# Selective-scan stage: the y sums collected through TensorE and written by ScalarE, two products moved from GpSimd to VectorE, the convolution split in two

### Which function is being tuned?

```python
x = silu(conv(x @ in_W) + conv_b)                 # 128 channels, L = 56*56
xs = stack([x0, x1, x0[..., ::-1], x1[..., ::-1]])        # x1: transposed image
delta = softplus(dt_W @ dts + dt_b)
h = h * exp(delta * A) + (delta * u) * B          # 16 states a channel, along L
ys = sum_n h * C + xs * Ds                        # four directions
y = ys[0] + flip(ys[2]) + T(ys[1] + flip(ys[3]))
y = layernorm(y) * og + ob
out = y @ out_W + skip_scale * xi
```

### What does the change do?

The addition of a round's sum to `ya` leaves VectorE: TensorE opens the PSUM sum with a matmul that brings in the past `ya` (or, in the first direction, x times Ds), and ScalarE copies the finished sum to `ya`, after its decay 4. Centring becomes a matmul with (identity minus mean), copied out by ScalarE. The skip becomes a matmul with a scaled identity ahead of the output projection, copied out by ScalarE. Silu and the tail's norm go from GpSimd to VectorE, one round later. The constant of delta is added by a matmul of three bfloat16 rows in place of a float32 matmul of 128 rows. The spread of B for the next round is put ahead of the first sum, and the convolution's six matmuls are cut in two halves, with the sum of states 1 and the small matmuls between them.

```diff
 # TensorE
                 def sum_states(T, off, k):
                     pe.wait_ge(p_s, done(PAIRS, T.t(off), 2 * k + 1))
                     if k == 0:
                         pe.wait_ge(yev, done(1, T.t(off - 1)))
+                        passing(pe, "pe")
+                        if T.q(off) == 0:
+                            pe.matmul(Y, Ds_d[:], inputs(T, off), start=True, stop=False)
+                        else:
+                            past, y = gathered(T, off)
+                            pe.matmul(y, ident[:], past, start=True, stop=False)
                     for g in range(NG):
...
-                                       start=(k == 0), stop=(k == NK - 1), tile_position=(0, g * DG))
+                                       start=False, stop=(k == NK - 1), tile_position=(0, g * DG))
...
-                    pe.matmul(S, neg_log[:], ones[:, 0:1].to_broadcast([P, CH]), start=True, stop=False)
+                    pe.matmul(S, neg_log[:], ones_b[:], start=True, stop=False)
...
-                    pe.matmul(M, ones_di[:], ya[:, bass.ds(c * CH, CH)], start=True, stop=True)\
+                    pe.matmul(M, centre[:], ya[:, bass.ds(c * CH, CH)], start=True, stop=True)\
...
-                    pe.matmul(m_ps[0:DM, 0:CH], w_out[:], yg[:], start=True, stop=True).then_inc(l_out, 1)
+                    pe.matmul(m_ps[0:DM, 0:CH], skip_d[:], skip, start=True, stop=False)
+                    pe.matmul(m_ps[0:DM, 0:CH], w_out[:], yg[:], start=False, stop=True).then_inc(l_out, 1)
...
                     prep_z(T, 3)
+                    spread_b(T, 1, 0)
                     sum_states(T, 0, 0)
-                    spread_b(T, 1, 0)
...
                     if T.i == 2:
-                        conv(v1, T.c, range(6), T)
+                        conv(v1, T.c, (0, 1, 2), T)
...
                     sum_states(T, 0, 1)
                     prep_small(T, 3)
+                    if T.i == 2:
+                        conv(v1, T.c, (3, 4, 5), T)
 # ScalarE
+                def add_y(T, off):
+                    act.wait_ge(y_mm, done(NK, T.t(off), NK - 1))
+                    if T.q(off) == 0:
+                        act.wait_ge(l_yc, done(1, T.u * NC + T.chunk(off)))
+                    passing(act, "act")
+                    to, y = gathered(T, off)
+                    act.copy(to, y).then_inc(yev, 1)
...
                     prep_bc(T, 2)
+                    if T.was(2):
+                        sigmoid(v0 + NC + T.c_was)
...
                     decay(T, 0, 4)
+                    add_y(T, -1)
                     prep_delta(T, 2)
...
+                    if T.i == 0:
+                        tail_centre(v, T.c)
...
+                    if T.i == 3:
+                        add_skip(v, T.par())
...
-                    if T.i == 2:
-                        conv(v + NC, T.c)
                     decay(T, 1, 1)
                     carry(T, 3)
                     if T.i == 2:
-                        sigmoid(v + NC)
+                        conv(v + NC, T.c)
 # GpSimd
                     product(T, 6)
-                    if T.i == 1:
-                        tail_norm(v, T.c)
                     product(T, 7)
-                    if T.i == 2:
-                        silu(v + NC, T.c)
 # VectorE
                     scan(T, 1)
-                    add_y(T, -1)
+                    if T.was(1):
+                        tail_norm(v_was, T.c_was)
                     scan(T, 2)
...
                     prep_du(T, 2)
+                    if T.was(2):
+                        silu(v_was + NC, T.c_was)
                     scan(T, 5)
-                    if T.i == 0:
-                        tail_centre(v, T.c)
                     scan(T, 6)
-                    if T.i == 3:
-                        add_skip(v, T.par())
```

More of the change, by code:

```diff
@@ L242, in build @@
             zeroed = sem("zeroed")
+            split = sem("split")
             f_load = [sem("f_load0"), sem("f_load1")]
@@ L647, in build @@
             xc_pad = sb("xc_pad", [P, LP], scope=s)
-            xs = sb("xs", [DM, 2, 8 * WP], scope=s)
+            xs = sb("xs", [P, 2, 8 * WP], scope=s)
             xN = sb("xN", [P, L], scope=s)
@@ L672, in build @@
             neg_ident = sb("neg_ident", [P, P], scope=s)
-            neg_log = sb("neg_log", [P, P], scope=s)
+            log3 = sb("log3", [P, 4], scope=s)
+            log3b = sb("log3b", [P, 3], BF16, scope=s)
+            neg_log = sb("neg_log", [3, P], BF16, scope=s)
+            ones_b = sb("ones_b", [3, CH], BF16, scope=s)
+            centre = sb("centre", [P, P], scope=s)
+            Ds_d = sb("Ds_d", [P, P], scope=s)
+            skip_d = sb("skip_d", [P, DM], scope=s)
             ex = s.enter_context(nc.psum_tensor("ex", [P, 2, 1024], F32))
@@ L688, in __init__, with was @@
                     self.last = a == NC - 1
+                    self.c_was = (self.n - 1) % NC
+                def was(self, i):
+                    return self.n > 0 and (self.n - 1) // NC == i
                 def t(self, off=0):
@@ L725, in state, with gathered @@
                 return hb[:, k, 1:NG * TW + 1].rearrange("p (g c) -> p g c", c=TW)[:, :, 0:CH]
+            def gathered(T, off):
+                q, c = T.q(off), T.chunk(off)
+                p = natural(q, c)
+                if q in (0, 2):
+                    return ya[:, bass.ds(p * CH, CH)], Y
+                return (ya[:].rearrange("p (h w) -> p w h", w=W)[:, bass.ds(p * 8, 8), :],
+                        Y.rearrange("p (w h) -> p w h", h=H))
             @block.sync
@@ L735, in load_skip @@
                     sp.wait_ge(l_bo, done(1, v - 1))
-                    sp.dma_start(xs[:, slot, :], d["xn"][bass.ds(((u + (UNITS - 1)) % UNITS) * DM, DM),
+                    sp.dma_start(xs[0:DM, slot, :], d["xn"][bass.ds(((u + (UNITS - 1)) % UNITS) * DM, DM),
                                                         bass.ds((c * 8 + 1) * WP, 8 * WP)]).then_inc(k_load, 16)
@@ L886, in tail_var, with tail_out @@
                     pe.matmul(M, ones_di[:], ysq[:], start=True, stop=True).then_inc(l_var, 1)
-                def tail_out(v, T=None):
+                def tail_out(v, slot, T=None):
                     m_free(T)
+                    pe.wait_ge(k_load, 16 * v + 16)
                     pe.wait_ge(l_bo, done(1, v - 1))
                     pe.wait_ge(l_yg, done(1, v))
-                    pe.matmul(m_ps[0:DM, 0:CH], w_out[:], yg[:], start=True, stop=True).then_inc(l_out, 1)
+                    skip = xs[:, slot, :].rearrange("p (h w) -> p h w", w=WP)[:, :, 1:1 + W]
+                    pe.matmul(m_ps[0:DM, 0:CH], skip_d[:], skip, start=True, stop=False)
+                    pe.matmul(m_ps[0:DM, 0:CH], w_out[:], yg[:], start=False, stop=True).then_inc(l_out, 1)
                 def m_read(T):
@@ L939, in body @@
                     if T.i == 2:
-                        conv(v1, T.c, range(6), T)
+                        conv(v1, T.c, (0, 1, 2), T)
                     if T.i == 3:
-                        tail_out(v, T)
+                        tail_out(v, T.par(), T)
                     sum_states(T, 0, 1)
                     prep_small(T, 3)
+                    if T.i == 2:
+                        conv(v1, T.c, (3, 4, 5), T)
                 pe.wait_ge(c_load, 32)
                 pe.wait_ge(zeroed, 3)
+                pe.wait_ge(split, 10)
                 with pe.Fori(0, NC) as c:
@@ L983, in _ @@
                 pe.wait_ge(l_ln, done(1, UNITS * NC + (NC - 1)))
-                with pe.Fori(0, NC) as c:
-                    tail_out(c + UNITS * NC)
+                for c in range(NC):
+                    tail_out(UNITS * NC + c, c % 2)
             @block.scalar
@@ L1089, in tail_affine, with tail_centre, add_skip @@
                                    scale=col("onorm_g")).then_inc(l_yg, 1)
+                def add_y(T, off):
[5 more added lines that the diff above has]
+                    act.copy(to, y).then_inc(yev, 1)
+                def tail_centre(v, c):
+                    act.wait_ge(l_mean, done(1, v))
+                    passing(act, "act")
+                    act.copy(yc[:, bass.ds(c * CH, CH)], M).then_inc(l_yc, 1)
+                def add_skip(v, slot):
+                    act.wait_ge(l_out, done(1, v))
+                    act.wait_ge(b_store, 16 * v)
+                    act.copy(bo[:, slot, :], m_ps[0:DM, 0:CH]).then_inc(l_bo, 1)
                 def transpose_x(c):
@@ L1149, in _ @@
                 turns(act, body)
+                add_y(Turn(UNITS, 0, 0), -1)
+                with act.Fori(0, NC) as c:
+                    tail_centre(c + UNITS * NC, c)
                 with act.Fori(0, NC) as c:
@@ L1152, in _ @@
                     tail_rs(c + UNITS * NC)
-                with act.Fori(0, NC) as c:
-                    tail_affine(c + UNITS * NC, c)
+                for c in range(NC):
+                    tail_affine(UNITS * NC + c, c)
+                    add_skip(UNITS * NC + c, c % 2)
```

(55 more changed lines are left out.)

### What does the profiler show before the change?

One profiled execution on the slowest core, in us unless ns is written; L12 is line 12 of the kernel. 1 busy time (PEld: TensorE's weight loads), 2 busy tenths in 40 slices (PEclk: granted clock), 3 DMA queues, 4 the chain that ended last, 5 costly groups with the idle time before them and its releaser, 6 DMA issues. The chain is left out here.

```text
span 25660.6 us, 306440 instructions
## 1 busy us (share of the span) xinstructions
PE 21806.5 (85%) x67164; PEld 7633.5 (30%) x67164; DVE 21746.1 (85%) x14552; ACT 15488.8 (60%) x30387; POOL 19837.6 (77%) x10550
## 2 busy tenths in 40 slices
PE   9999999888888888888888888888888888888888
PEld 3444444322222222222222222222222222222223
DVE  4444444599999999999999999999999999999994
ACT  2222222466666666666666666666666666666665
POOL 0000000399999999999999999999999999999995
PEclk9999999988888888888888888888888888888888
DMA  0000000367776776776776776777677777677765
GB/s 23 20 15 15 16 15 16 70 150 150 151 151 150 151 151 149 152 151 150 151 151 149 151 151 150 150 151 151 150 151 151 150 151 151 149 150 151 151 150 136
DMA packets 2037244, 3202.95 MB, mean 125 GB/s; under 512 B 315720, under 2 KB 2026504, under 8 KB 2026640
## 3 DMA queue, kind: packets, MB, share of 16 engines
q1 hardware_dynamic: 2035344, 3182.87, 57.1%
HBM read 1402.39 MB, written 131.24 MB: 60 GB/s over the span
## 5 line engine op out<-in xcount | busy, mean ns | idle before, releaser
L1233 DVE TENSOR_TENSOR_SCAN hb<-ex,hb 128x898 f32<-128x898 f32 x7168 | 14278.4, 2016 | 356.2 <-ACT ex L998 355.8
L1164 POOL TENSOR_TENSOR prod<-hb,wb 128x896 f32<-128x896 f32 x7168 | 13696.8, 1929 | 781.5 <-DVE hb L1233 616.5
L998 ACT ACTIVATE ex<-wb,A 128x448 f32<-128x448 f32 x14340 | 8545.0, 629 | 4099.5 <-DVE hb L1233 4064.0
L1177 POOL TENSOR_TENSOR hb<-wb 128x896 f32<-128x896 f32 x2688 | 5613.5, 2088 | 0.0
L827 PE MATMUL y_ps<-prod,sum_n 128*32 128x448 f32 x28704 | 3792.3, 607 | 1610.8 <-POOL prod L1164 1610.2
L1243 DVE TENSOR_TENSOR hb<-wb,d_ps 128x1792 f32<-128x1792 f32 (+1 forms) x2689 | 4539.1, 1688 | 208.6 <-PE d_ps L818 208.6
L818 PE MATMUL d_ps<-bcs,sel_b 32*128 32x448 f32 x5378 | 3230.2, 685 | 657.9 <-DVE hb L1243 656.2
L564 POOL TENSOR_TENSOR xh<-xc,rs 128x448 f32<-128x448 f32 x112 | 142.6, 1294 | 4664.7 <-ACT rs L516 4664.7
L532 ACT ACTIVATE pex<-pp 128x448 f32<-128x448 f32 x1400 | 760.4, 543 | 3263.1 <-PE pp L401 3222.5
L603 DVE TENSOR_TENSOR acc<-acc,pex 128x448 f32<-128x448 f32 x1344 | 856.0, 637 | 1745.8 <-ACT pex L532 1735.8
L827 PEld LDWEIGHTS y_ps<-prod,sum_n 128*32 128x32 f32 x28704 | 599.8, 112 | 4100.2 <-POOL prod L1164 3221.3
(11 more groups left out here) (163 smaller groups left out, 23337.6 us busy)
## 6 DMA issues: line engine op xcount, KB each, us to landing
wb<-st SPq DMA_DIRECT2D x14368, 112.0 KB, 2.3
wb<-scratch_bc SPq DMA_DIRECT2D x3588, 336.0 KB, 5.7
scratch_bc<-bcs SPq DMA_DIRECT2D x898, 56.0 KB, 6.6
xc_pad<-scratch_xn SPq DMA_DIRECT2D x34, 841.0 KB, 10.1
xc_pad<-scratch_xn SPq DMA_DIRECT2D x34, 840.8 KB, 13.4
xg<-in_x SPq DMA_DIRECT2D x9, 3136.0 KB, 10.2
scratch_xn<-xnp SPq DMA_DIRECT2D x8, 3364.0 KB, 9.6
xs<-scratch_xn SPq DMA_DIRECT2D x231, 116.0 KB, 2.6
```

The costliest lines, as they stand in the source:

```text
L998: ins = act.activation(ex[:, s % 2, 512 * i + 63 * (1 - i):512 * i + 63 * (1 - i) + CH], wb[:, T.par(off), DL + g, :], ACT.Exp, scale=A[:, ...
L1164: pool.tensor_tensor(prod[:, s % 4, :, :], state(k)[:, g:g + 2, :], wb[:, T.par(), CN + k:CN + k + 1, :].to_broadcast([P, 2, CH]), ALU.mult)\
L1177: pool.tensor_tensor(state(k)[:, g:g + 2, :], wb[:, T.par(), DU + g:DU + g + 2, :], wb[:, T.par(), b:b + 1, :].to_broadcast([P, 2, CH]), A ...
L1233: dve.tensor_tensor_scan(o, a, o, 0.0, ALU.mult, ALU.add).then_inc(h_s, 1)
```

### What were the times without the change?

| | |
|---|---|
| median of 3 runs | 25664.48 us (25663.56 to 25668.66) |
| profiled execution | 25662.41 us, span 25660.6 us |
| TensorE busy | 21806.5 us, 85% |
| VectorE busy | 21746.1 us, 85% |
| GpSimd busy | 19837.6 us, 77% |
| ScalarE busy | 15488.8 us, 60% |
| granted TensorE clock, mean | 0.872 |

### What happened to the run time?

The edit saved 1.6% of the run time.

The changed kernel takes 25264.68 us, the median of 4 runs (25242.05 to 25267.14), against 25666.57 us (25663.56 to 25669.48) for the kernel before on the same chip: ratio 0.9841, 95% interval 0.9824 to 0.9859, 402 us less. The forecast was 25125 us with a range of 24900 to 25430 us.

The account below looks back on a forecast made before the run. VectorE and GpSimd were taken to share the scan stage's bound. Of VectorE's 0.81 us a round relief, 0.6 us was expected to arrive: 896 x 0.6 = 540 us, hence 25125 us, range 24900 to 25430 us.

Parts of the forecast that it names:

- VectorE's relief: VectorE in the scan stage: loses 1001.5 us, gains some 275 us of silu and norm; about 725 us less, 0.81 a round.
- the earlier delta: Delta chain on TensorE: with three bfloat16 rows delta comes over a microsecond earlier, paying for ScalarE's copy ahead of it.
- ScalarE's brake: ScalarE gets about 0.8 us a round more and is already late between decays 5 and 6; 0.6 of 0.81 us arrives.
- both engines bound the stage: Scan stage: the bound is shared; GpSimd is busy 21.55 us of a 22.97 us round, and VectorE is as full.
- The round of 22.97 us: Scan stage before the change: GpSimd's 7141 products in 20500 us are 892.6 rounds, so a round takes 22.97 us.
- the room above GpSimd's own work: GpSimd without silu and norm keeps 21.55 us a round, so no round can shrink by more than about 1.4 us.
- the fetch of ya costs what the constant did: TensorE: the matmul fetching ya costs about what the float32 constant did (1.86 us), but off the delta chain.
- the rival case: ScalarE's copies delay decays 5 and 6, ya's fetch delays the first sum; about 25840 us; slower by over 0.2%: chance 0.09.

### Why was the prediction right, and where it was off?

The forecast was 540 us faster, 25125 us; the kernel got 402 us faster, 25265 us (ratio 0.9841, interval 0.9824 to 0.9859), within the range given. The limit of the stage was read rightly. Of the terms, VectorE's relief was too large, the earlier delta failed, and ScalarE's brake was put too high; the errors go in part against each other, so that the time came out this near is in part luck.

**The main cause.** In the scan stage VectorE and GpSimd are both nearly full: from 5500 to 24500 us they were busy for 96.7% and 96.3% of the time before, and are for 96.9% each after. The change takes work from both: from VectorE the additions to `ya`, the centring and the skip, from GpSimd silu and norm. It also orders TensorE's list so that what both wait for comes in time. The round went from 22.66 to 22.17 us, by 0.49 us. VectorE's busy time in it fell from 21.90 to 21.48 us, which is 0.42 of them; the rest is less waiting.

Taken singly, the addition to `ya` is the largest part: with VectorE adding again and the rest of the change kept, the kernel took 25774 us, 509 us more (with 204 us more of silu and norm, which came to stand at other moments of GpSimd's list). But moving only that addition to TensorE and ScalarE in the kernel before made it 54 us slower, 25710 us against 25656 beside it, although VectorE had 583 us less to do: GpSimd's 19837 us stayed, TensorE got 973 us more, and VectorE's waits rose, for the decays from 355.8 to 520.1 us and for delta from 108.3 to 465.9 us. The other parts each have a price too when undone: silu and norm back on GpSimd 98 us, the float32 constant 109 us, TensorE's old order 161 us. These four sum to 877 us where the change gained 402, so they are not shares of it: what one part is worth depends on the others being there. TensorE's clock does not explain the gain: its mean granted clock is 0.894 in the changed kernel, and 0.901 and 0.896 in the slower ones with the float32 constant and with the old order.

**That both engines bound the stage: right.** Silu and norm back on GpSimd took 475 us from VectorE and made the kernel slower; the addition back on VectorE left GpSimd's work as it was and made it slower as well. Neither engine alone sets the time.

**That VectorE would lose 725 us: the term that was mis-sized.** The prediction took 1001.5 us from VectorE and gave it silu and norm. The 1001.5 us did go. But silu and norm were put at 0.61 us each, 275 us, after the centring, which read one of its operands from PSUM. With both operands in SBUF they took 1644 and 966 ns, 585 us, so the net relief was 417 us, 0.47 us a round in place of 0.81. They stood until GpSimd's running instruction ended. GpSimd's product behind them was slowed in turn, 1929 to 1953 ns on average, 172 us of the 512 that GpSimd had lost. A kernel whose silu and norm read one operand from PSUM, a block of the decays in place of x and y (its results are others, so it measures the time alone), took 25119 us: the two operations took 610 and 595 ns, as estimated, and the products 1930 ns. That is 537 us less than the kernel before beside it. The forecast of 540 us is what this kernel does; since other terms below were off as well, part of that agreement is chance.

The Trainium skill, "SBUF — State Buffer", section "Who interferes with whom", says that a VectorE instruction with two SBUF inputs contends with a GpSimd instruction that reads SBUF. Its section "SBUF: two separate sides" says that the one that starts first has the shared ports for the whole instruction and the other is blocked fully. The trace agrees with the blocking of VectorE: all 406 silus and norms from 6000 to 24000 us end 0.47 to 0.50 us after GpSimd's instruction. GpSimd's next product, in two rounds of the trace, is stretched by 0.37 and 0.52 us over 1.93, about as long as VectorE's turn.

**The round of 22.97 us: wrong, 22.66.** The count of products came from a stretch that reached past the end of the stage. It carried no term but the room above GpSimd's own work, put at 1.4 us and really about 1.1.

**That delta would come over a microsecond earlier: this failed.** The constant at the head of the chain fell from 1.86 to 0.55 us, but the whole chain on TensorE only from 5.48 to 5.01 us in two rounds, one of each kernel, and from 4.85 to 4.62 us a round over 5500 to 24500 us. The matmuls behind the constant got slower, 0.92 to 1.38 us for the last pair, as a larger part of them ran at the lower clock level (granted clock 0.50), which lasted until near the end of the chain in both kernels. With the float32 constant put back the chain was 0.09 us a round longer than in the changed kernel, and the kernel took 109 us more, 0.12 us a round. So the 0.23 us do not pay for ScalarE's copy to `ya`, 0.75 us a round. ScalarE's wait for the chain fell from 1495.4 to 807.6 us over 5500 to 24500 us, 1.78 to 0.94 us a round, which is little more than the length of that copy: ScalarE comes later to a delta that is hardly earlier.

**That the fetch of ya costs what the constant did: right in size.** From 5500 to 24500 us the matmuls that bring in the past `ya`, or x times Ds, took 1016.9 + 221.1 us, 1.44 us a round; the constant had taken 1333.7 us, 1.59 a round. The reasons differ. The constant's 1.86 us were two passes at the lower clock level (granted clock 0.50). The fetch took 1.86 us too in the quarters that read `ya` down its columns, but at the higher level (1.00), and 1.02 us in the quarter that reads it in a row. GpSimd's wait for the sums rose from 115.8 to 212.8 us in that stretch, as the rival case had said. With TensorE's old order it was larger still, 544.2 us over the program against 345.4 in the changed kernel, and the kernel took 25426 us.

**That ScalarE would hold back a part: in direction only.** ScalarE got 741 us more, 0.83 us a round, as forecast. The prediction let that cost 0.2 us of the 0.8 us a round, some 190 us. VectorE's wait for the decays rose from 355.8 to 386.8 us over the program, 31 us, and 402 us of the net relief of 417 us arrived. With the short silu and norm of the kernel that reads PSUM the wait does grow, from 333.3 us before to 459.7 us between 5500 and 24500 us.

What stays open: the centring and the skip were not tried alone, neither was the moved spread of B without the split convolution, and how the 402 us divide cannot be said where the parts do not add.

### What carries over to other kernels?

When two engines are both nearly full, work taken from one of them can be worth nothing until the other, and the chain that feeds both, get room as well (583 us less on VectorE alone made this kernel 54 us slower); test a part alone and also with the rest in place before giving it a price. Work handed from GpSimd to VectorE should, where it can, have an operand in PSUM, or stand where GpSimd is idle: its cost is otherwise set by what GpSimd is doing at that moment. Take the duration of an operation from a row with the same memories of its operands, not only the same shape. And price a shorter matmul by its whole chain: here 1.31 us less at the head of a chain at the lower clock level were 0.47 us less at its end.

### What did the runs show of the hardware?

- The same product of 128x448 float32 on VectorE took 625 ns with GpSimd idle; on average 966, 1229, 1644 or 2291 ns beside a busy GpSimd, depending on where in GpSimd's list it fell; and 595 to 610 ns with one operand in PSUM.
- In the chain of delta the granted clock rose from 0.50 to 1.00 only near the chain's end, at about 11521.5 us in the kernel before and 11407.6 us in the changed one, with TensorE busy without a gap. Taking 1.31 us from the chain's first matmul left the last pair of its matmuls on the lower level for longer: it took 1.38 us in place of 0.92.
- A float32 matmul whose moving operand is read with a step of 56 elements takes nearly twice as long: of the 609 fetches of `ya` seen from 6000 to 24000 us the third that reads in a row took 1.02 us, the others 1.86 to 1.90. Timeline of the changed kernel, in contiguous reading (i = 1) and with the step (i = 2):

```profile
11409.71 1.02 PE L852 MATMUL y_ps<-ya,ident 128*128 128x448 f32 x2
```

```profile
11519.57 1.86 PE L852 MATMUL y_ps<-ya,ident 128*128 128x448 f32 x2 [0.52 <-issue]
```

The windows view of the same moments (length, PE, PEld, ACT, granted clock, DMA share, GB/s) shows 1.00, the 2.4 GHz level, for both:

```profile
11409.70:11410.60 0.90, 0.89 (x2) 0.30 (x2) 0.00 (x0) 1.00 0.50 98
11519.50:11521.40 1.90, 1.83 (x6) 0.34 (x8) 0.00 (x0) 1.00 1.08 225
```

The Trainium skill, "SBUF — State Buffer", section "Door 1: The DMA port swizzle", speaks of 16-byte lines and of a penalty for each access that crosses to a new one. 1.86 against 1.02 us agrees with that in direction: with the step each float32 element lies on a line of its own.
